# Third layer's attention: GpSimd collects seven of sixteen exponential tiles, TensorE sums the other nine and the collected one

**Trace summary.** One profiled execution on the slowest core, in us unless ns is written; L12 is line 12 of the kernel. 1 busy time (PEld: TensorE's weight loads), 2 busy tenths in 40 slices (PEclk: granted clock), 3 DMA queues, 4 the chain that ended last, 5 costly groups with the idle time before them and its releaser, 6 DMA issues. The chain is left out here.

```text
span 1942.2 us, 19974 instructions
## 1 busy us (share of the span) xinstructions
PE 1516.2 (78%) x6620; PEld 617.9 (32%) x6700; DVE 1475.8 (76%) x1703; ACT 1215.3 (63%) x1438; POOL 223.9 (12%) x116
## 2 busy tenths in 40 slices
PE   5998758776678887678778787775977679999985
PEld 4664323332232223222222122233532143434332
DVE  4335348989839999899999999967766757887873
ACT  6666556764459996589888888863118824444432
POOL 0000067767300000000000000002001000000000
PEclk9999879999979998799999999986989969999998
DMA  8105312222222220344443444332446325555531
GB/s 318 55 1 214 157 54 69 63 65 70 74 88 87 87 87 22 136 135 163 152 162 130 152 162 162 131 104 71 184 161 201 124 89 172 165 172 162 173 108 44
DMA packets 83037, 239.25 MB, mean 123 GB/s; under 512 B 10531, under 2 KB 14766, under 8 KB 79086
## 3 DMA queue, kind: packets, MB, share of 16 engines
q1 hardware_dynamic: 82934, 237.96, 36.5%
HBM read 201.03 MB, written 36.90 MB: 123 GB/s over the span
## 5 line engine op out<-in xcount | busy, mean ns | idle before, releaser
L1434 ACT ACTIVATE l_E<-l_ps 128x1024 f32<-128x1024 f32 x256 | 252.3, 1012 | 28.7 <-PE l_ps L1383 28.4
L1428 ACT ACTIVATE l_ps<-l_X,l_ad 128x1024 f32<-128x1024 f32 x171 | 191.2, 1118 | 39.4 <-DVE l_X L1455 28.7
L2196 PE MATMUL l_acc<-l_W,l_hW 128*128 128x512 f32 x384 | 188.5, 614 | 12.5 <-DVE l_W L2336 6.0
L935 DVE TENSOR_TENSOR_SCAN l_hs<-l_dA,l_state,l_dBu 128x512 f32<-128x512 f32 x128 | 156.8, 1267 | 52.5 <-POOL l_dBu L679 39.1
L2285 ACT ACTIVATE l_U<-l_ps,l_e 128x1024 f32<-128x1024 f32 x96 | 106.7, 1112 | 139.7 <-PE l_ps L2185 139.7
L1394 PE MATMUL l_acc<-l_E,l_V 128*32 128x512 f32 x1024 | 140.5, 621 | 64.9 <-ACT l_E L1434 41.9
L1380 PE MATMUL l_ps<-l_rows,ident_b 128*128 128x512 bf16 x489 | 153.5, 392 | 42.5 <-DMA l_BT<-adj_masks 19.8
L1226 ACT ACTIVATE l_t<-l_masked,l_ad 128x1024 bf16<-128x1024 f32 x180 | 180.9, 1257 | 0.0
L2336 DVE TENSOR_TENSOR l_W<-l_U,adjT 128x1024 f32<-128x1024 f32 x96 | 117.4, 1223 | 64.1 <-ACT l_U L2285 63.6
L1455 DVE SCALAR_TENSOR_TENSOR l_X<-adjT,w_L_eW,l_AS 128x1024 f32<-128x1024 f32 x128 | 157.1, 1278 | 5.4 <-DMA l_AS<-l_as_rows 5.4
L1455 DVE SCALAR_TENSOR_TENSOR l_X<-adjT,w_L_eW,x_nat 128x1024 f32<-128x1024 f32 x128 | 157.2, 1278 | 0.0
(11 more groups left out here) (326 smaller groups left out, 2517.5 us busy)
## 6 DMA issues: line engine op xcount, KB each, us to landing
l_BT<-adj_masks SPq DMA_DIRECT2D x128, 512.0 KB, 3.3
l_mk<-l_masks SPq DMA_DIRECT2D x96, 512.0 KB, 3.6
adjT<-in_adjT SPq DMA_DIRECT2D x16, 1024.0 KB, 5.7
l_bc<-l_b_rows SPq DMA_DIRECT2D x64, 256.0 KB, 3.0
l_masks<-l_mk SPq DMA_DIRECT2D x32, 512.0 KB, 3.7
adj_bf<-l_adj_b SPq DMA_DIRECT2D x32, 256.0 KB, 2.0
adj_masks<-l_mask SPq DMA_DIRECT2D x16, 512.0 KB, 2.9
l_BT<-l_masks SPq DMA_DIRECT2D x16, 512.0 KB, 3.8
```

The source lines that it names most:

```text
L935: v.tensor_tensor_scan(hs[:, g % HR, cb, :], dA[:, (CB * g + cb) % AR, :], dBu[:, g % 2, cb, :], state[:, g % DS, cb:cb + 1], ALU.mult, AL ...
L1428: act.activation(ps[:, g % PR, :, :].rearrange("p q c -> p (q c)"), X[:, g % XR, :], ACT.Prelu, bias=ad[:, jb, h:h + 1], alpha=0.2).then_i ...
L1434: act.activation(E[:, g % ER, :], ps[:, g % PR, :, :].rearrange("p q c -> p (q c)"), ACT.Exp).then_inc(s_e, 1)
L2196: mm = pe.matmul(acc[:, q, :], hW[:, jb, :], W[:, g % 2, ds(q * CH, CH)], start=jb == 0, stop=jb == NB - 1, skip_group_check=True)
```

**Old kernel.**

- median of 3 runs: 1947.12 us (1942.95 to 1953.84)
- profiled execution, its own time / its span: 1943.93 us / 1942.2 us
- busy in the span: PE, DVE, ACT, POOL: 1516.2, 1475.8, 1215.3, 223.9 us
- stretch 1583 to 1885 us (this function): PE, DVE, ACT, POOL busy: 287.07, 241.65, 122.94, 0.00 us of 302.00
- granted TensorE clock there: 0.98

**Task.**

```python
def _gat_head(h, node_adj, edge_adj, W, a):
    hW = h @ W
    hp = (node_adj > 0).astype(hW.dtype) @ hW
    hm = (node_adj < 0).astype(hW.dtype) @ hW
    e_plus = leaky_relu(concatenate([hp, hm], axis=1) @ a, ALPHA)[:, 0]
    e_minus = leaky_relu(concatenate([hm, hp], axis=1) @ a, ALPHA)[:, 0]
    att = where(edge_adj > 0, e_plus[None, :], NEG_INF)
    att = where(edge_adj < 0, e_minus[None, :], att)
    att = softmax(att, axis=1)          # 2048 x 2048
    return att * edge_adj @ hW
...
edge_support = sum of _gat_head over 3 heads / 3
```

**Change tried.** GpSimd copies the exponentials of unit 1 of each group into a tile `G` and adds those of units 3, 5, 7, 9, 11 and 13 to it. TensorE sums the pairs (0, 2), (4, 6), (8, 10), (12, 14) after units 2, 6, 10 and 14, and the pair of unit 15 and `G` after unit 15: five `sums` a group in place of eight. ScalarE's wait for a free tile of `U` follows this (`released`). The copied sums `denS` now lie in `G`, so GpSimd's first copy of a group waits until TensorE has turned those of the group before; `de` now lies in `e2`.

```diff
@@ -2121,19 +2121,23 @@
         M = k.sb(ctx, "l3_M", [P, N], BF16)
         mk = k.sb(ctx, "l3_mk", [P, MR, 2, HALF], BF16)
         U = k.sb(ctx, "l3_U", [P, UR, HALF])
+        G = k.sb(ctx, "l3_G", [P, HALF])
         W = k.sb(ctx, "l3_W", [P, 2, HALF])
         accS = k.sb(ctx, "l3_accS", [P, HALF])
-        denS = k.sb(ctx, "l3_denS", [P, CH])
+        denS = G[:, 0:CH]
         rden = k.sb(ctx, "l3_rden", [P, 2, 4])
-        de = k.sb(ctx, "l3_de", [P, NB, H3])
         ones = k.sb(ctx, "l3_ones", [P, P // 4])
         es = k.x
         wk = w["L3_gat_W"]
-        names = ("const", "hW_product", "hW", "M_product", "M", "logits", "masked", "exp", "weighed", "den_summed",
+        names = ("gathered", "const", "hW_product", "hW", "M_product", "M", "logits", "masked", "exp", "weighed", "den_summed",
                  "weighted_sum", "acc_kept", "den_kept", "den_turned", "rden", "acc_turned", "head_added", "rden_step")
-        (s_const, s_hp, s_hw, s_mp, s_m, s_a, s_b, s_e, s_w, s_den, s_pv, s_ak, s_dk, s_dt, s_rd, s_at, s_es, s_rs) = (
+        (s_ga, s_const, s_hp, s_hw, s_mp, s_m, s_a, s_b, s_e, s_w, s_den, s_pv, s_ak, s_dk, s_dt, s_rd, s_at, s_es, s_rs) = (
             k.sem("l3a_" + n) for n in names)
         s_mks = [k.sem("l3a_masks%d" % n) for n in range(MR)]
+
+        GATHERED = [jb for jb in range(NB - 2) if jb % 2]
+        SUMMED = [(0, 2), (4, 6), (8, 10), (12, 14), (NB - 1, None)]
+        NG, NS = len(GATHERED), len(SUMMED)
 
         def of(g):
             hg, jb = divmod(g, NB)
@@ -2196,16 +2200,20 @@
                         mm = pe.matmul(acc[:, q, :], hW[:, jb, :], W[:, g % 2, ds(q * CH, CH)], start=jb == 0, stop=jb == NB - 1, skip_group_check=True)
                     mm.then_inc(s_pv, 1)
 
-                def sums(g):
-                    h, half, jb = of(g)
+                def sums(n, pair):
+                    first, second = SUMMED[pair]
+                    g = n * NB + (first if second is None else second)
                     pe.wait_ge(s_e, g + 1)
-                    if jb == 1:
-                        pe.wait_ge(s_dk, g // NB)
-                    for a in range(2):
+                    if pair == 0:
+                        pe.wait_ge(s_dk, n)
+                    if second is None:
+                        pe.wait_ge(s_ga, NG * (n + 1))
+                    for a, jb in enumerate((first, second)):
+                        src = G[:, :] if jb is None else U[:, (n * NB + jb) % UR, :]
                         for q in range(2):
                             r = a * 2 + q
-                            mm = pe.matmul(den[ds(r * (P // 4), P // 4), :], ones[:, :], U[:, (g - 1 + a) % UR, ds(q * CH, CH)],
-                                           start=jb == 1, stop=jb == NB - 1, skip_group_check=True, tile_position=(0, r * (P // 4)))
+                            mm = pe.matmul(den[ds(r * (P // 4), P // 4), :], ones[:, :], src[:, ds(q * CH, CH)],
+                                           start=pair == 0, stop=pair == NS - 1, skip_group_check=True, tile_position=(0, r * (P // 4)))
                     mm.then_inc(s_den, 1)
 
                 def turn_den(n):
@@ -2217,7 +2225,7 @@
                     else:
                         pe.wait_ge(s_m, 4 * (n // 2 + 1))
                     for b in range(4):
-                        mm = pe.transpose(tb[:, b, :], denS[:, ds(b * P, P)], k.ident[:, :])
+                        mm = pe.transpose(tb[:, b, :], G[:, ds(b * P, P)], k.ident[:, :])
                     mm.then_inc(s_dt, 1)
 
                 def turn_acc(n, q):
@@ -2242,8 +2250,10 @@
                     if g + 1 < GROUPS * NB:
                         mask(g + 1)
                     weigh(g)
-                    if jb % 2:
-                        sums(g)
+                    if jb in (2, 6, 10, 14):
+                        sums(g // NB, jb // 4)
+                    if jb == NB - 1:
+                        sums(g // NB, NS - 1)
                     if jb == 1 and half == 0 and h:
                         project(h, 3)
                     if g >= NB:
@@ -2261,6 +2271,20 @@
                 turn_acc(GROUPS - 1, 0)
                 turn_acc(GROUPS - 1, 1)
 
+            @block.gpsimd
+            def _(pool):
+                for n in range(GROUPS):
+                    for a, jb in enumerate(GATHERED):
+                        g = n * NB + jb
+                        pool.wait_ge(s_e, g + 1)
+                        if a == 0:
+                            if n:
+                                pool.wait_ge(s_dt, n)
+                            pool.tensor_copy(G[:, :], U[:, g % UR, :]).then_inc(s_ga, 1)
+                        else:
+                            pool.wait_ge(s_ga, NG * n + a)
+                            pool.tensor_tensor(G[:, :], G[:, :], U[:, g % UR, :], ALU.add).then_inc(s_ga, 1)
+
             @block.scalar
             def _(act):
 
@@ -2276,18 +2300,26 @@
                         act.wait_ge(s_pv, NB * (2 * h - 1) + 4 * c + 4)
                     act.activation(hW[:, 4 * c:4 * c + 4, :], tb[:, :, :], ACT.Copy).then_inc(s_hw, 1)
 
+                def released(g):
+
+                    n, jb = divmod(g, NB)
+                    if jb in GATHERED:
+                        act.wait_ge(s_ga, NG * n + GATHERED.index(jb) + 1)
+                    else:
+                        act.wait_ge(s_den, NS * n + [jb in pair for pair in SUMMED].index(True) + 1)
+
                 def exps(g):
                     h, half, jb = of(g)
                     act.wait_ge(s_b, g + 1)
                     if g >= UR:
                         act.wait_ge(s_w, g - UR + 1)
-                        act.wait_ge(s_den, (g - UR) // 2 + 1)
+                        released(g - UR)
                     act.activation(U[:, g % UR, :], ps[:, g % 2, :, :].rearrange("p q c -> p (q c)"), ACT.Exp, bias=e2[:, jb, 0, h:h + 1]).then_inc(s_e, 1)
 
                 def keep_sums(n):
-                    act.wait_ge(s_den, 8 * (n + 1))
+                    act.wait_ge(s_den, NS * (n + 1))
                     act.wait_ge(s_dt, n)
-                    act.activation(denS[:, :], den[:, :], ACT.Copy).then_inc(s_dk, 1)
+                    act.activation(denS, den[:, :], ACT.Copy).then_inc(s_dk, 1)
                     act.wait_ge(s_pv, NB * (n + 1))
                     act.wait_ge(s_at, 2 * n)
                     act.activation(accS[:, :], acc[:, :, :].rearrange("p q c -> p (q c)"), ACT.Copy).then_inc(s_ak, 1)
@@ -2314,7 +2346,7 @@
             @block.vector
             def _(v):
                 v.memset(ones[:, :], 1.0).then_inc(s_const, 1)
-                v.tensor_tensor(de[:, :, :], e2[:, :, 1, :], e2[:, :, 0, :], ALU.subtract).then_inc(s_const, 1)
+                v.tensor_tensor(e2[:, :, 1, :], e2[:, :, 1, :], e2[:, :, 0, :], ALU.subtract).then_inc(s_const, 1)
 
                 def logits(g):
                     h, half, jb = of(g)
@@ -2325,7 +2357,7 @@
                     if g >= 2:
                         v.wait_ge(s_e, g - 1)
                     v.wait_ge(s_mks[g % MR], 16 * (g // MR + 1))
-                    v.scalar_tensor_tensor(ps[:, g % 2, :, :].rearrange("p q c -> p (q c)"), mk[:, g % MR, 0, :], de[:, jb, h:h + 1],
+                    v.scalar_tensor_tensor(ps[:, g % 2, :, :].rearrange("p q c -> p (q c)"), mk[:, g % MR, 0, :], e2[:, jb, 1, h:h + 1],
                                            M[:, ds(half * HALF, HALF)], ALU.mult, ALU.add).then_inc(s_a, 1)
 
                 def weighed(g):
```

**Forecast.** The prediction took a two-unit loop through exponential, VectorE, matmuls, sums and mask to bound the stage. Late release +24 us and exposed work about 12 made 1947 + 36 = 1983 us, range 1961 to 2000.

**After the run.** New time over old: 1.061, so slower.

The kernel became slower: 2062.5 us median (2062.41 to 2067.41) against 1945.9 us for the kernel before, ratio 1.061 (95% interval 1.058 to 1.063). The profiled execution's span is 2060.7 us; all of the loss lies in this function.

The account below looks back on a forecast made before the run.

Parts of the forecast that it names:

- GpSimd's operations fit into the group, so collecting costs no wait: In the attention stage, GpSimd's seven operations of about 2.36 us fit a group of some 50 us; collecting costs no wait.
- A tile released late makes a round of four units 12.97 us instead of 11.96: Exponentials of units 3, 7, 11 and 15 wait for the preceding unit's sums: +1.0 us in twenty-four rounds, +24 us.
- 36 us in all for late release and exposed work, less the sums: Over the whole stage, +24 us for late release and about 12 us for exposed work, added to 1947 us.
- exposed work for the previous group: VectorE's additions and divisors, about 3.3 us, leave its pauses for the chain in five groups: up to +16, counted about 12.
- If the late release cost nothing, VectorE alone would bound four units at 10.0 us and the kernel would be at 1910: VectorE bounds four units at 10.0 us, the stage loses 24 x 1.9 us, about 1910 us; chance of faster 0.05.

**Why the prediction was wrong.**

The main cause: **each addition on GpSimd held VectorE up for about two microseconds, and VectorE is on the stage's critical chain.** With GpSimd's work left out of the changed kernel (its seven units a group are then in no sum) the time was 1994.4 us instead of 2062.5, so it costs 68.1 us. The kernel before, with 42 such additions on a tile that nobody waits for, took 2014.6 us instead of 1945.1: the same loss, 69.5 us, with nothing else changed but where one small tile lies.

The changed kernel lost 116.6 us, 1945.9 to 2062.5. The whole sum, each step a kernel measured beside runs of the kernel before with a median of 1945.1 us:

| step | time | difference |
|---|---|---|
| before | 1945.1 us | |
| 18 of 48 sums off TensorE, nothing else | 1934.9 us | -10.1 |
| and units paired so that tiles are released late | 1994.4 us | +59.5 |
| and GpSimd's 42 operations (the change) | 2062.5 us | +68.1 |

In the other order GpSimd costs 85.4 us (1934.9 to 2020.4, one run) and the late release (a tile of exponentials is summed, and so free, one unit later) 42.1. No run tells where the 17 us between the two orders come from. Blocking that falls into pauses which the late release has already made can't be all of it: in rounds without other work two additions cost 4.0 us under the late release and 3.1 us (14.00 against 10.86) with adjacent pairs. The clock differs too: with adjacent pairs TensorE's granted clock in the stage was 0.99 without GpSimd and 0.90 with it, under the late release 0.97 and 0.92.

**"GpSimd's operations fit into the group, so collecting costs no wait": wrong, and this is the step that failed.** Their data were indeed ready in time: ScalarE waited only 3.1 us in all for GpSimd. But the prediction counted only waits on data. From another layer it took GpSimd's 2.36 us an addition and put the effect on VectorE at nothing; that term measured 68.1 us. In that layer nothing did happen to VectorE, as this timeline of the kernel before shows:

```profile
301.03 1.19 DVE L942 TENSOR_TENSOR l_hs<-l_hs,l_C 128x1024 f32<-128x1024 f32 x1
301.04 4.66 POOL L679 TENSOR_TENSOR l_dBu<-adjT,l_bc 128x1024 f32<-128x1024 f32 x2
```

That VectorE product has the same size and runs beside two GpSimd products without being held up; but its second operand, `C`, lies in PSUM. In the attention both large VectorE operations read two tensors from SBUF (`U` and the adjacency; `mk` and `M`), and both are held. The kernel after shows the difference within one GpSimd addition (timeline, start and length), first in the second group, then in the fourth:

```profile
1686.02 3.38 POOL L2286 TENSOR_TENSOR l_G<-l_G,l_U 128x1024 f32<-128x1024 f32 x1 [8.82 <-ACT l_U L2317]
1687.11 1.12 DVE L2391 TENSOR_SCALAR x_nat<-l_tb,l_rden 128x128 f32<-128x128 f32 x4
...
1688.15 2.34 DVE L2360 SCALAR_TENSOR_TENSOR l_ps<-l_mk,l_e,l_M 128x1024 f32<-128x1024 bf16 x1
...
1824.83 3.39 POOL L2286 TENSOR_TENSOR l_G<-l_G,l_U 128x1024 f32<-128x1024 f32 x1 [8.82 <-ACT l_U L2317]
1825.93 1.12 DVE L2393 SCALAR_TENSOR_TENSOR x_nat<-l_tb,l_rden,x_nat 128x128 f32<-128x128 f32 x4
...
1826.96 2.34 DVE L2360 SCALAR_TENSOR_TENSOR l_ps<-l_mk,l_e,l_M 128x1024 f32<-128x1024 bf16 x1
```

The four `tensor_scalar` operations that read their tensor from PSUM (1.12 us together) run at full speed beside GpSimd; the logits behind them, with two SBUF tensors, end 1.09 us after GpSimd's end (1689.40). The second part has the same instruction twice, `scalar_tensor_tensor`: with one tensor in PSUM (`tb`) and one in SBUF the four took their usual 1.12 us, with both in SBUF one took 2.34 instead of 1.28. The Trainium skill states this in "SBUF — State Buffer", section "Who interferes with whom": a VectorE instruction with two SBUF inputs contends with a GpSimd instruction that reads SBUF, the later one blocks until the first is done, and one with at most one SBUF input outside the two-port modes does not contend. The traces agree on both halves: 3.38 us in place of 1.28 with two SBUF tensors, 1.19 us unchanged with one of them in PSUM.

The blocks fit the size. In the changed kernel a round of four units with two additions and no other work is 16.8 us (from 1616.22 to 1633.00 below), without GpSimd 12.78: 4.0 us, against 2 x 2.1 us by which the two held VectorE operations are longer (3.38 and 3.36 instead of 1.28 and 1.22).

```profile
1616.22 1.06 PE L2215 MATMUL l_den<-l_U,l_ones 128*32 128x512 f32 x8
...
1633.00 1.06 PE L2215 MATMUL l_den<-l_U,l_ones 128*32 128x512 f32 x8
```

**"A tile released late makes a round of four units 12.97 us instead of 11.96": right in its mechanism and near in size.** Without GpSimd it measured 12.78. Its terms were off by little and in both directions: the prediction had 8.76 us for VectorE's four weighings and three logits, 1.24 from the exponential's start to the weighing and 1.0 behind the start of the sums; in that kernel they took 8.44 (1601.79 to 1610.23), 1.15 and 1.22. The 1.24 was a misreading, as in the kernel before the exponential starts at 1706.85 and the weighing at 1707.99. With the ring of three tiles, units 3, 7, 11 and 15 reuse the tile of the first unit of a pair summed only after the unit just before them; the exponential, the weighing, the products and the sums then run one after another.

**"36 us in all for late release and exposed work, less the sums": mis-sized.** With the same split and no GpSimd it is +49.3 us. At the clean round's 0.82 us, 24 rounds give 19.7 of it, in place of 24; the other 29.6 us were put at 12. The exposed work for the previous group is about half of them: in five groups the first two rounds take about 14.6 and 14.1 us instead of 12.8, some 15 us in all. Another 8 us or so come from TensorE's clock, for which the prediction had no term (below). The last 6 us are not accounted for.

**"If the late release cost nothing, VectorE alone would bound four units at 10.0 us and the kernel would be at 1910": wrong in size, though the prediction called it the strongest way to the other side.** With adjacent pairs and no GpSimd a round without other work takes 10.86 us and the kernel 1934.9. Of the two pairs of units in a round one still has its sums and still takes 5.98 us; only the other falls to 4.88. So a sum taken away saves 1.1 us there, and only some 0.3 us in the first two rounds of the five groups in which VectorE also has work for the group before (mostly 11.6 and 11.7 us instead of 11.96). That gives about 11 us over the stage, where the kernel measured 10.1.

**The clock: not in the prediction, about eight microseconds, and in this order of steps it came with the late release.** The stage's granted clock is 0.92 of full speed, before it was 0.98. Where it falls to the lower of its two levels, 1.2 GHz, four products take up to 3.68 us in place of the 1.98 us they take at 2.4. The kernel after, timeline of TensorE: at 1987.38 it has run a mask, then it waits 2.06 us for VectorE:

```profile
1985.55 1.98 PE L2200 MATMUL l_acc<-l_W,l_hW 128*128 128x512 f32 x4 [0.44 <-DVE l_W L2368]
1987.38 0.59 PE L2189 MATMUL l_ps<-l_mk,ident_b 128*128 128x512 bf16 x2
1990.03 3.68 PE L2200 MATMUL l_acc<-l_W,l_hW 128*128 128x512 f32 x4 [2.06 <-DVE l_W L2368]
```

Four rounds are 18.3 us long instead of 16.8, and each of them holds such slow products; in three groups the last two units take 6.1 to 6.5 us between sums instead of 5.56, with slow products as well. That is 8.5 us together. With GpSimd's work left out it is much the same: one round of 14.5 us instead of 12.8 and four group ends of 6.9 to 7.3 instead of 5.56, 7.9 us. With adjacent pairs and no GpSimd no four products of the stage took over 2.1 us. So, as far as these rounds show, the clock is part of the late release's 59.5 us and hardly of GpSimd's 68.1. These are readings of rounds that have a full-speed one to compare with; slow products stand in other rounds too, and no run was made to separate the clock.

**What to carry to other kernels.**

Before work moves to an idle GpSimd, look at what VectorE reads at that time. Where its operations have two SBUF tensors, VectorE pays for the GpSimd operations: here 68.1 us for 42 of them, 1.6 us each, against 2.34 us that an addition takes at best. A GpSimd duration from a place where VectorE reads PSUM tells nothing of it. When sums are regrouped, follow the ring of buffers: a tile freed one unit later made one serial chain of rounds that had overlapped and cost 59.5 us, six times what the regrouping gave.

**What was not expected of the hardware.**

GpSimd and VectorE do not slow each other gradually: a held VectorE operation ends some 1.1 us after GpSimd's end, at whatever point of the GpSimd operation it began. GpSimd is held as well (3.38 us behind a weighing, 2.34 us at best). An operation on 128x8 numbers in SBUF took up to 2.1 us (0.17 us in the kernel before), while the reduction just ahead of it, which reads PSUM, took its usual 0.16 us beside GpSimd. The kernel after, timeline:

```profile
1667.86 3.13 POOL L2286 TENSOR_TENSOR l_G<-l_G,l_U 128x1024 f32<-128x1024 f32 x1
...
1668.72 0.16 DVE L2375 TENSOR_REDUCE l_rden<-l_tb 128x8 f32<-128x16 f32 x1
1668.91 2.11 DVE L2377 TENSOR_SCALAR l_rden<-l_rden 128x8 f32<-128x8 f32 x1
```

That operation, a `tensor_scalar`, reads only one tensor from SBUF. So two SBUF tensors are not the only case in which VectorE is held here; no run tells why this one is. A GpSimd copy holds VectorE too: the weighing begun inside the copy of 1.04 us took 1.54 us. That the place of the operands decides for the two large operations rests on reading these traces; no run moved an operand of them to PSUM.
